# A transformer layer's products in one plain fp32 pass instead of split fp32r passes

**Profiler page.** How to read it: one execution, slowest core, us unless ns; L and a number is a source line. 1 busy time by engine, 2 the same in 40 slices (tenths; PEclk the granted TensorE clock), 3 DMA queues, 4 the chain that set the end, 5 groups by cost and what they waited for, 6 DMA issues and landing times.

```text
span 657.4 us, 16799 instructions
## 1 busy us (share of the span) xinstructions
PE 617.6 (94%) x4860; PEld 521.8 (79%) x4860; DVE 472.1 (72%) x2315; ACT 502.3 (76%) x1610; POOL 305.4 (46%) x350
## 2 busy tenths in 40 slices
PE   1878999999999999999999999999998999999996
PEld 1656787888878878888887878878777999999995
DVE  5468778757766775776776687666657888888884
ACT  3276867877786787777779678668787999999994
POOL 1133335244343343334343342545336877878773
PEclk9998999999999999999999999999999999999999
DMA  7144201000000100100010010003000000000010
GB/s 200 36 125 167 80 7 46 8 5 27 22 0 15 38 0 5 33 16 4 17 33 0 5 37 12 6 19 105 2 1 8 25 31 24 24 32 24 24 34 32
DMA packets 23601, 21.87 MB, mean 33 GB/s; under 512 B 4928, under 2 KB 22800, under 8 KB 23568
## 3 DMA queue, kind: packets, MB, share of 16 engines
q1 hardware_dynamic: 21664, 18.85, 9.4%
q10 hardware_dynamic: 1904, 2.62, 1.4%
HBM read 10.23 MB, written 4.19 MB: 22 GB/s over the span
## 4 chain that ended last, share of the span: by engine, by line
PE 54%; ACT 21%; DVE 13%; issue 10%; DVEq 1%; DMA 1%; POOL 0%; ACTq 0%
ACT probs L645 15%; PE ps_job L1106 7%; PE ps_job L1108 6%; PE ps_job L1107 6%; PE ps_o L1241 5%; PE ps_o L1242 5%; PE ps_y L1155 4%; PE ps_z L1241 4%; PE ps_z L1242 4%; PE ps_th L1252 4%; PE ps_pt L1136 4%; PE ps_score L1125 4%; DVE xn L910 3%; ACT y_hi L667 2%; DVE probs L870 1%
## 5 line engine op out<-in xcount | busy, mean ns | idle before, releaser
L645 ACT ACTIVATE probs<-probs,neg_max 120x128 f32<-120x128 f32 (+3 forms) x544 | 207.0, 383 | 114.6 <-DVE neg_max L870 114.4
L547 POOL TENSOR_TENSOR probs<-probs,row_rec 120x512 f32<-120x512 f32 (+1 forms) x144 | 134.5, 955 | 279.0 <-DVE row_rec L881 279.0
L645 ACT ACTIVATION_READ_ACCUMULATOR probs<-probs,neg_max 120x1 f32 (+2 forms) x544 | 102.9, 189 | 0.0
L870 DVE CUSTOM_DVE_ANT_0 probs<-ps_score,mask_block 120x128 f32<-120x128 f32 (+1 forms) x416 | 92.5, 281 | 6.5 <-issue 6.3
L574 POOL TENSOR_TENSOR q<-w_raw,gain 128x1024 f32<-128x1024 f32 x32 | 77.3, 2414 | 38.9 <-ACT w_raw L705 38.9
L1155 PE MATMUL ps_y<-pt,v_all 128*64 128x240 f32 (+3 forms) x576 | 71.3, 368 | 12.0 <-ACT pt L657 5.8
L1106 PE MATMUL ps_job<-wo_hi,y_hi 128*128 128x256 f32 x256 | 78.2, 306 | 0.3 <-DVE x_all L847 0.3
L1125 PE MATMUL ps_score<-kb,q 64*120 64x128 f32 (+3 forms) x1088 | 77.6, 281 | 0.8 <-DVE neg_max L870 0.5
L1125 PEld LDWEIGHTS ps_score<-kb,q 64*120 64x120 f32 (+2 forms) x1088 | 64.3, 180 | 15.9 <-issue 9.7
L1108 PE MATMUL ps_job<-wo_hi,y_lo 128*128 128x256 f32 x256 | 72.3, 282 | 0.0
L1107 PE MATMUL ps_job<-wo_lo,y_hi 128*128 128x256 f32 x256 | 72.2, 282 | 0.0
(11 more groups left out here) (144 smaller groups left out, 1488.6 us busy)
## 6 DMA issues: line engine op xcount, KB each, us to landing
x_all<-in_L_attn_X_dram SPq DMA_DIRECT2D x8, 512.0 KB, 3.6
out_dram<-pt SPq DMA_DIRECT2D x32, 128.0 KB, 1.7
w_raw<-in_L_ffn_w_dram SPq DMA_DIRECT2D x2, 1024.0 KB, 5.9
v_all<-v_st SPq DMA_DIRECT2D x16, 112.0 KB
st_wq<-in_L_attn_Wq_dram ACTq DMA_DIRECT2D x1, 1024.0 KB, 8.3
st_wo<-in_L_attn_Wo_dram ACTq DMA_DIRECT2D x4, 256.0 KB, 10.5
v_all<-v_st SPq DMA_DIRECT2D x16, 64.0 KB
v_all<-v_all SPq DMA_DIRECT2D x56, 4.0 KB
```

The lines of the kernel that those rows point to most:

```text
L547: pool.tensor_tensor(p, p, row_rec[0:un.rows, un.slot, 0:2 * un.groups].unsqueeze(2) .to_broadcast([un.rows, 2 * un.groups, un.keys]), ALU ...
L645: last = act.activation(p, p, ACT.Exp, scale=-1.0, bias=neg_max[0:un.rows, un.slot, 2 * r + g:2 * r + g + 1], accum_out=row_sum[0:un.rows, ...
L870: last = dve.tensor_tensor_reduce(probs[0:un.rows, u // 2 % 3, un.slot, group, 0:un.keys], ps_score[g][0:un.rows, col:col + un.keys], mask ...
```

**Timings so far.**

| what | value |
|---|---|
| profiled execution, its own time | 659.23 us |
| span of the profile | 657.4 us |
| TensorE matmul (PE) busy | 617.6 us, 94%, 4860 records |
| TensorE weight load (PEld) busy | 521.8 us, 79% |
| ScalarE (ACT) busy | 502.3 us, 76% |
| VectorE (DVE) busy | 472.1 us, 72% |
| GpSimd (POOL) busy | 305.4 us, 46% |
| granted TensorE clock, mean | 0.997 |
| busy in 160 to 210 us (attention) | PE 49.42, DVE 34.32, ACT 38.38 of 50 us |
| busy in 550 to 600 us (feed-forward) | PE 50.00, DVE 42.96, ACT 48.38 of 50 us |
| first projection product starts | 19.11 us |

**Task.**

```python
# X (8, 512, 256); 16 heads, 4 key/value heads, HEAD_DIM 64; w1 (1024, 256), w2 (256, 1024)
x = X
x = x + _L0_attn_ref(_layernorm(x), Wq, Wk, Wv, Wo)
x = x + _L0_ffn_ref(_layernorm(x), ln1_g, ln1_b, w1, b1, ln2_g, ln2_b, w2, b2)

# _L0_attn_ref
Q = (X @ Wq).reshape(b, t, N_HEADS, d)
K = (X @ Wk).reshape(b, t, N_KV_HEADS, d)      # repeated to 16 heads, as V
V = (X @ Wv).reshape(b, t, N_KV_HEADS, d)
logits = jnp.einsum('bthd,bshd->bhts', Q * scale, K)
P = softmax(masked logits)
Y = jnp.einsum('bhts,bshd->bthd', P, V)
return Y.reshape(b, t, N_HEADS * d) @ Wo

# _L0_ffn_ref
h = layer_norm(x, ln1_g, ln1_b)
h = jnp.einsum('bsd,hd->bsh', h, ternary_quant(w1)) + b1
h = jax.nn.gelu(h, approximate=False)
h = layer_norm(h, ln2_g, ln2_b)
out = jnp.einsum('bsh,dh->bsd', h, ternary_quant(w2)) + b2
```

**Modification.** All split tiles become one fp32 tile, every product one plain matmul for each pair of operands. VectorE's subtractions go. ScalarE alone takes X, F and the attention's outputs out of PSUM; the feed-forward's transposed rows, which ScalarE and VectorE both read, are now copied by VectorE alone. The weights of the attention are loaded straight into their place, with Wq's columns put in order by eight strided transfers, and the constants of the feed-forward part are loaded at the start into tiles of their own. ScalarE runs a small exponential at the start. Half of the masks are joined a little later.

```diff
-        wq_hi, wq_lo = (sb(f"wq_{s}", [P, KD, NH * HD], F32R) for s in ("hi", "lo"))
+        wq = sb("wq", [P, KD, NH * HD])
...
-            y_hi, y_lo = (sb(f"y_{s}", [P, REP, T], F32R, attn) for s in ("hi", "lo"))
+            y_all = sb("y_all", [P, REP, T], scope=attn)
...
+        def load_queries(eng, pair):
+
+            cols = slice(8 * HD * pair, 8 * HD * (pair + 1))
+            for k in range(KD):
+                for g in range(2):
+                    eng.dma_start(wq[:, k, cols].rearrange("p (j g d) -> p j g d", j=REP, g=2)[:, :, g],
+                                  Wq[k * P:(k + 1) * P, cols].rearrange("p (g j d) -> p j g d", j=REP, g=2)[:, :, g])\
+                       .then_inc(wq_loaded[pair], 16)
...
-            def y_hi_part(b, d):
+            def y_part(b, d):
                 act.wait_ge(y_mm, at(b, ROUNDS, 2 + d + 1))
                 for toks, cols in output_columns(2 * d):
-                    last = act.activation(by_queries(y_hi, toks), by_rows(cols), ACT.Copy)
-                last.then_inc(y_hi_done, 1)
+                    last = act.activation(by_queries(y_all, toks), by_rows(cols), ACT.Copy)
+                last.then_inc(y_free, 1)
...
-            def y_lo_part(b, d):
-                dve.wait_ge(y_hi_done, at(b, ROUNDS, 2 + d + 1))
-                for toks, cols in output_columns(2 * d):
-                    last = dve.tensor_tensor(by_queries(y_lo, toks), by_rows(cols), by_queries(y_hi, toks).bitcast(F32),
-                                             ALU.subtract)
-                last.then_inc(y_free, 1)
-
...
-            def transposed_lo(n, t):
+            def transposed(n, t):
                 if active(n, t):
                     for h in range(2):
-                        dve.wait_ge(th_hi, n * 8 + (2 * t + h + 1))
-                        dve.tensor_tensor(ht_lo[:, 512 * h:512 * h + 512], ps_th[h][:, :],
-                                          ht_hi[:, 512 * h:512 * h + 512].bitcast(F32), ALU.subtract)\
-                            .then_inc(th_free, 1)
+                        dve.wait_ge(th_mm, n * 8 + (2 * t + h + 1))
+                        dve.tensor_copy(ht[:, 512 * h:512 * h + 512], ps_th[h][:, :]).then_inc(th_free, 1)
...
-            def split_matmul(dst, terms):
+            def product(dst, terms):
+
                 n = len(terms)
-                for i, (s_hi, s_lo, m_hi, m_lo) in enumerate(terms):
-                    pe.matmul(dst, s_hi, m_hi, start=(i == 0), stop=False)
-                    pe.matmul(dst, s_hi, m_lo, start=False, stop=False)
-                    last = pe.matmul(dst, s_lo, m_hi, start=False, stop=(i == n - 1))
+                for i, (stationary, moving) in enumerate(terms):
+                    last = pe.matmul(dst, stationary, moving, start=(i == 0), stop=(i == n - 1))
                 return last
...
-            def ternary_matmul(dst, terms, first=True, final=True):
-
-                n = len(terms)
-                for i, (a_hi, a_lo, w) in enumerate(terms):
-                    pe.matmul(dst, a_hi, w, start=(first and i == 0), stop=False)
-                    last = pe.matmul(dst, a_lo, w, start=False, stop=(final and i == n - 1))
-                return last
-
...
                     for h in range(2):
-                        last = ternary_matmul(ps_z[t % 2][:, 512 * h:512 * h + 512],
-                                              [(fx_hi[:, t % 2, i * P:(i + 1) * P], fx_lo[:, t % 2, i * P:(i + 1) * P],
-                                                t1T[:, i, 512 * h:512 * h + 512]) for i in range(KD)])
+                        last = product(ps_z[t % 2][:, 512 * h:512 * h + 512],
+                                       [(fx[:, t % 2, i * P:(i + 1) * P], t1T[:, i, 512 * h:512 * h + 512])
+                                        for i in range(KD)])
```

More of the change, by code:

```diff
@@ L7 @@
 F32 = mybir.dt.float32
-F32R = mybir.dt.float32r
 ALU = mybir.AluOpType
@@ L76, in layer_kernel @@
         x_all = sb("x_all", [P, NT, D])
-        wq_hi, wq_lo = (sb(f"wq_{s}", [P, KD, NH * HD], F32R) for s in ("hi", "lo"))
-        wk_hi, wk_lo = (sb(f"wk_{s}", [P, KD, NKV * HD], F32R) for s in ("hi", "lo"))
-        wv_hi, wv_lo = (sb(f"wv_{s}", [P, KD, NKV * HD], F32R) for s in ("hi", "lo"))
-        wo_hi, wo_lo = (sb(f"wo_{s}", [P, KO, D], F32R) for s in ("hi", "lo"))
+        wq = sb("wq", [P, KD, NH * HD])
+        wk = sb("wk", [P, KD, NKV * HD])
+        wv = sb("wv", [P, KD, NKV * HD])
+        wo = sb("wo", [P, KO, D])
         w_raw = [sb(f"w_raw{i}", [P, KF * D]) for i in range(2)]
-        t1T = sb("t1T", [P, KD, HID], F32R)
-        t2T = sb("t2T", [P, KF, D], F32R)
+        t1T = sb("t1T", [P, KD, HID])
+        t2T = sb("t2T", [P, KF, D])
         xn = sb("xn", [P, NQ, D])
-        bias1 = xn[:, :, :].rearrange("p n d -> p (n d)")
+        bias1 = sb("bias1", [P, HID])
+        gain1 = sb("gain1", [P, D])
+        gain2 = sb("gain2", [P, HID])
+        h_square = sb("h_square", [P, HID])
+        f_xm = sb("f_xm", [P, 2, D])
+        fx = sb("fx", [P, 2, D])
         bias2 = sb("bias2", [P, D])
@@ L117, in layer_kernel @@
         scale2 = sb("scale2", [P, 4])
[L119 to L124, removed]
         attn = ExitStack()
         with attn:
-            y_hi, y_lo = (sb(f"y_{s}", [P, REP, T], F32R, attn) for s in ("hi", "lo"))
+            y_all = sb("y_all", [P, REP, T], scope=attn)
             pt = sb("pt", [P, 2, 512], scope=attn)
[L131 to L134, removed]
+            xt = sb("xt", [P, KD, T], scope=attn)
             qq = [sb(f"q{i}", [P, T // 2, REP, 2], scope=attn) for i in range(2)]
[L137 to L140, removed]
             v_st = sb("v_st", [P, NQ - 1, NKV * HD], scope=attn)
@@ L165, in layer_kernel @@
         f_xb = probs[:, 0, :, :, :].rearrange("p s j c -> p (s j c)").rearrange("p (t d) -> p t d", d=D)
-        ht_hi, ht_lo = (y[:, 0:2, :].rearrange("p j t -> p (j t)") for y in (y_hi, y_lo))
+        ht = y_all[:, 0:2, :].rearrange("p j t -> p (j t)")
         f_out = pt[:, :, :].rearrange("p a (b d) -> p (a b) d", d=D)
@@ L183, in layer_kernel @@
         x_loaded = sem("x_loaded")
-        aw_loaded = [sem(f"aw_loaded{i}") for i in range(4)]
+        wk_loaded = sem("wk_loaded")
+        wq_loaded = [sem(f"wq_loaded{i}") for i in range(2)]
+        wv_loaded = sem("wv_loaded")
+        wo_loaded = sem("wo_loaded")
         w_loaded = [sem(f"w_loaded{i}") for i in range(2)]
@@ L295, in layer_kernel @@
         LAST_WRITER = (1, 4, 6, 8)
+        PRE_AT = {4: [("X", 0, 1), ("X", 1, 1)], 5: [("K", 0, 1), ("Q", 0, 1)], 6: [("Q", 1, 1)],
+                  7: [("Q", 2, 1), ("V", 0, 1)], 8: [("Q", 3, 1), ("V", 1, 1)]}
         ORDER = [j for d in range(ROUNDS) for j in JOBS_AT[d]]
-        HI_ORDER = [j for j in ORDER if j[0] in "XF"]
-        ACT_JOBS = [j for j in ORDER if j[0] == "Q" and j[1] not in (3, 7) or j[0] == "T"]
-        JOBS, HIS = sum(j[2] < 2 for j in ORDER), sum(j[2] < 2 for j in HI_ORDER)
+        PRE_ORDER = [j for d in PRE_AT for j in PRE_AT[d]]
+        ACT_JOBS = [j for j in ORDER if j[0] == "Q" and j[1] not in (3, 7) or j[0] in "XTF"]
+        JOBS = sum(j[2] < 2 for j in ORDER)
         PREV_JOBS, NEXT_JOBS, LAST_JOBS, FIRST_JOBS = (sum(j[2] == r for j in ORDER) for r in (-1, 1, 3, 5))
-        NEXT_HIS = sum(j[2] == 1 for j in HI_ORDER)
         assert JOBS % JOB_BANKS == 0
@@ L315, in jobs_of @@
         def jobs_of(phase, d):
-            return [j for j in JOBS_AT[d] if has(phase, j[2])]
+            return PRE_AT.get(d, []) if phase == PRE else [j for j in JOBS_AT[d] if has(phase, j[2])]
         RING_JOBS = B * JOBS + FIRST_JOBS + LAST_JOBS - PREV_JOBS
@@ L327, in job_offset @@
                 return JOB_BANKS * (jobs_in(JOB_BANKS - 1) + AFTER_JOBS.index(job)) + JOB_BANKS - 1 - B * JOBS
-            n = [j for j in ORDER if has(phase, j[2])].index(job)
+            n = (PRE_ORDER if phase == PRE else [j for j in ORDER if has(phase, j[2])]).index(job)
             return n + (JOBS if phase == PRE else NEXT_JOBS if phase == FIRST else FIRST_JOBS - PREV_JOBS + NEXT_JOBS)
@@ L346, in late_jobs_before @@
             return [(before, (b[0], b[1] - 1), j) for j in jobs_of(before, ROUNDS - 1)[1:]] if before is not None else []
-        def hi_offset(phase, job):
-            n = [j for j in HI_ORDER if has(phase, j[2])].index(job)
-            return n + (HIS if phase == PRE else NEXT_HIS)
         def bank_free(b, offset):
@@ L432, in _ @@
             sp.dma_start(x_all[:, 0:NQ, :], x_tiles[:, 0:NQ, :]).then_inc(x_loaded, 16)
+            sp.wait_ge(wq_loaded[0], 64)
+            load_queries(sp, 1)
+            for pair in range(2):
+                for a in range(2):
+                    sp.dma_start(wo[a * HD:(a + 1) * HD, REP * pair:REP * (pair + 1), :],
+                                 Wo.rearrange("(p a j d) n -> p a d j n", p=2, a=2, j=REP)[pair, a])\
+                      .then_inc(wo_loaded, 16)
```

(127 more changed lines are left out.)

41 lines of the change are left out of this document (7 added, 34 removed).

**Outcome.** Run time went up by 20.1%.

The changed kernel takes 792.06 us, the median of four runs (790.98 to 792.14), beside 659.35 us (659.19 to 659.64) for the kernel before: a ratio of 1.2008, 95% interval 1.1988 to 1.2029. It is 132.7 us slower.

The account below looks back on a forecast made before the run. TensorE was taken to bound both halves. From 659 us, +44 for the attention, +98 for the second half and -5 for the setup gave 796 us, 8 in 10 between 778 and 812.

Parts of the forecast that it names:

- That TensorE bounds both halves: Whole kernel: TensorE sets the pace in attention and second half; its longest wait between 160 and 360 us totals 1.2 us.
- The price of a plain product: TensorE: a plain product is two records, 0.88 us at 512 columns and 0.455 at 256, dearer than the passes it replaces.
- The attention: Attention, per batch: 20 wide products (+0.18 each) and 40 narrow (+0.10) make +7.5 us, less 2, so +5.5 us.
- late starts: TensorE: each fp32r group starts about 0.08 us late, an estimate; plain products give back 2 us a batch, 0.2 a tile.
- The attention as a whole: Attention, all 8 batches: +5.5 us each on a filled engine, +44 us in all.
- The feed-forward part: Second half, per tile: 4 x 0.42 + 8 x 0.21 = +3.4 us, less 0.2, so +3.2; over 32 tiles +98 us.
- The setup: Before the first product: splitting of the weights and first input goes away, -5 us.
- The way to the other side: TensorE: ordinary plain products take one record of 0.44 or 0.23; attention ends on ScalarE, near 590 us; chance of faster 0.03.

**Why the prediction was right.**

The forecast was 796 us (778 to 812); 792.06 was measured. The main cause of the loss is that one plain fp32 product holds TensorE longer than the two or three fp32r passes that it replaces, on a TensorE that already set the pace: 0.86 us against 0.69 or 0.46 for 512 columns, 0.43 against 0.36 or 0.24 for 256. With the feed-forward products alone made plain the kernel took 760.77 us, +100.2; with the attention's alone 700.89 us, +40.3; both beside 660.6 us.

- **That TensorE bounds both halves** held. Where VectorE got 46 us of work back in the changed kernel, a second pass over the attention's outputs that again had to end before the bank came free, it took 792.19 us beside 792.06. So ScalarE alone taking these outputs out bought nothing that can be measured.
- **The price of a plain product, read from the bias products of the kernel before**, was taken as two records, 0.88 us for 512 columns and 0.455 for 256. It measured 0.86 and 0.43 in the feed-forward part, a little less: the stretches of bias products that the prediction read end with one longer step to the scores behind them (0.52 us after seven steps of 0.43, 0.31 after steps of 0.22), and that step is not part of the product. In the attention the same price holds: an O job of four products takes 1.83 us, seven steps of 0.216 and one, its first, of 0.32. By the Trainium skill (FP8 and Floating Point Precision, section TensorE Precision Notes) a true fp32 product goes four times through the array, as high and low halves of each operand with each other. The trace agrees in size, 0.86 us being 3.7 fp32r passes of 0.23 and 0.43 being 3.6 of 0.12; it shows two records for each product, and not four.
- **The attention** was put at +5.5 us a batch, as +7.5 for the products less 2 that 24 late starts of fp32r groups would give back, and at +44 us in all. A batch in the loop went from 56.0 to 61.5 us, +5.5, but by other terms, so this number was in part luck. From start to start a wide product costs 0.16 us more (0.86 against 3 x 0.233) and a narrow one 0.08 (0.432 against 3 x 0.118), which makes +6.3, not +7.5. The late starts give next to nothing back: behind attention outputs the first record of a plain O job is just as late (0.32 us to the second, where 0.22 follow; before 0.22, where 0.12 follow), and behind transposes an fp32r job starts that much sooner after the last transpose (0.03 us instead of 0.10) as its second pass is late. Only 22 of the 24 jobs have products; the two of X are transposes. What closes the sum is 0.8 us a batch less between the scores and what follows them. Some 0.5 of it are short waits of TensorE before the attention outputs (1.2, 0.4 and 0.3 us in total between 160 and 360 us) that the kernel before still had and the kernels with plain attention products have not; the rest stays open.
- **The attention as a whole** grew by 40.3 us, so the sum over 8 batches was 4 us too high. In the profiled executions with the attention's products alone made plain and of the kernel before it is 41.5 us: 3.2 before the second X transposes, 4.3 from there to the third, 27.5 in the five batches up to the last X transposes, 6.5 from there to the first full tile, none behind it. The first of these stretches holds a batch's Q, K and V without its O, the last a batch and the O jobs of one more; by 5.5 us a batch, 2.2 of it for O (12.39 to 14.54 from start to start), they would have grown by 3.3, 5.5, 27.5 and 7.7. So what is missing lies in the second and the last, where TensorE is not yet, or no longer, busy throughout: its waits fall there from 2.7 to 0.9 us and from 5.5 to 3.8, and the dearer products fill that time.
- **The feed-forward part** was put at +3.2 us a tile and +98 us; it measured +3.12 and +100.2. The prices taken were 0.02 us too high for each product, and the 0.2 us a tile taken off for late starts did not come; the two nearly cancel.
- **The setup** was put at -5 us. The first projection product starts at 13.38 us instead of 19.11, and from the third X transposes on the changed kernel leads the kernel with plain attention products alone by 5.3 us. Outside the products the change is worth 7.8 us (140.5 less 132.7), by medians with intervals of about 3 and 2 us. Besides the lead, the traces show 1.9 us in the last tiles, where TensorE's waits for the copies of the transposed rows fall from 3.2 to 1.3 us; the prediction left this out. Another 1.3 us are two waits in the last attention rounds (0.8 us for a copy of the probabilities, 0.5 us for the low part of the next rows) that the kernel with plain attention products alone still has and the changed kernel has not. Which of the changes in the setup makes the lead was not tried.
- **The way to the other side**, that pairs of records belong to the bias products' broadcast operand alone, did not come: every plain product has two records. The 590 us named for it was probably too low as well. The kernel before with one fp32r pass for each product, 0.23 or 0.12 us and so shorter still than one record of a plain product, took 615.06 us (at a mean granted clock of 0.921), and the 7.8 us of the other parts of the change do not make up the difference.

The terms missed by little, and partly against each other: 4 us too much in the attention, 2 us too little in the feed-forward part, and 3 us more gained elsewhere than was taken off; so the sum is 4 us below the forecast.

**What to carry to other kernels.**

One instruction in the source need not be one pass on the engine. Before passes are merged, look for a product of the new kind that the kernel already has, count its records against the products in the code, and take the step from start to start; here eight records for four products told the price. And where TensorE never waits, work taken off VectorE and ScalarE buys nothing: 76 and 29 us of it left their records while the kernel became 132.7 us slower, and removed passes show in the trace only at the start and in the last rounds and tiles, where TensorE did wait. A limit that is full also answers differently in the two directions: in the attention 6.3 us a batch of dearer products cost 5.5, but leaving out some 19 us gained only 2 to 6.

**What was not expected.**

With less work for TensorE its clock was lower. In the kernel before with one fp32r pass for each product it waits up to 3 us at a time, and the granted clock falls in every stretch of the attention from 60 us on, where the kernels before and after had 1.00 (stretches: busy time and records of PE, PEld, DVE, ACT and POOL, granted clock, DMA share, GB/s):

```profile
60.00:110.00 50.00, 39.89 (x309) 29.43 (x306) 38.83 (x231) 37.87 (x151) 20.15 (x28) 0.86 0.16 49
110.00:160.00 50.00, 38.20 (x337) 28.81 (x337) 37.45 (x245) 42.10 (x167) 20.83 (x29) 0.97 0.06 16
160.00:210.00 50.00, 40.77 (x344) 30.82 (x340) 37.96 (x244) 40.83 (x165) 21.26 (x30) 0.93 0.06 17
...
500.00:550.00 50.00, 40.48 (x248) 31.93 (x246) 42.78 (x89) 49.65 (x91) 42.74 (x34) 1.00 0.09 29
```

The mean over the run was 0.921, so for some stretches TensorE ran at the lower of its two levels, 1.2 instead of 2.4 GHz. In the feed-forward part its waits of 0.3 to 0.5 us each left the clock at 1.00. How much of the 615 us this costs was not isolated.

The share of weight loads does not tell whether TensorE has time left. By the Trainium skill (Perfetto Trace Analysis, section Identifying the Most-Contended Engine) the busy share of matmuls is no good measure of how close a kernel is to roofline, and the busy share of weight loads, beside the useful arithmetic done, is to be used instead. The trace agrees that the matmul share misleads: it rose from 94% to 97% while the same products took 132.7 us more, and the share of weight loads fell from 79% to 66%. But the 34% in which no weights are loaded are no time that TensorE could use as it stands: it had no wait left between 160 and 360 us. A plain record of 512 columns lasts 0.43 us to the next start and has one load of 0.19 us, an fp32r record 0.23 us with a load of its own. In this kernel the steps from start to start and the waits tell the limit.
